# Register fills, gather order and a split last stretch in a routed two-layer kernel

**Profile.** The page is one execution under the profiler, slowest core; times in us unless marked ns, Lnnn a source line. Parts: engine busy times, 40 slices in busy tenths (PEclk is TensorE's granted clock), DMA queues, the critical chain, the costliest instruction groups (busy, mean ns, idle before and its releaser), DMA issues.

```text
span 207.4 us, 3153 instructions
## 1 busy us (share of the span) xinstructions
PE 186.3 (90%) x1059; PEld 158.7 (77%) x1059; DVE 107.3 (52%) x241; ACT 78.1 (38%) x138; POOL 92.6 (45%) x116
## 2 busy tenths in 40 slices
PE   4783399798999999999999999999999999999950
PEld 1641388686888888888888888888888888888840
DVE  3752348769568789888898834231121112111150
ACT  2333256558343646343434344323223232323210
POOL 6665810053065756646464732265523422243233
PEclk9999589999999999999999999999999999999995
DMA  5336195000000000000000000000000000000002
GB/s 171 111 77 227 30 260 179 0 2 0 5 0 0 3 0 0 0 3 0 0 0 3 0 2 0 3 25 25 25 28 0 0 0 0 3 0 0 0 25 76
DMA packets 6781, 6.67 MB, mean 32 GB/s; under 512 B 2928, under 2 KB 6000, under 8 KB 6768
## 3 DMA queue, kind: packets, MB, share of 16 engines
q1 hardware_dynamic: 6000, 4.40, 7.1%
q0 software_dynamic: 768, 2.10, 3.4%
HBM read 5.44 MB, written 1.05 MB: 31 GB/s over the span
## 4 chain that ended last, share of the span: by engine, by line
PE 83%; DVE 5%; DMA 4%; POOL 3%; issue 2%; DVEq 1%; POOLq 1%; ACT 1%; ACTq 0%
PE bank L395 44%; PE bank L522 22%; PE bank L442 4%; PE bank L466 4%; DMA x_sb<-in_x,src 4%; PE bank L488 3%; PE bank L499 2%; POOL out_x L303 1%; POOL x_sb L297 1%; PE bank L454 1%; PE bank L404 1%; PE bank L431 1%; DVEq L190 1%; DVE d_pk L833 1%; POOLq L38 1%
## 5 line engine op out<-in xcount | busy, mean ns | idle before, releaser
L329 POOL TENSOR_TENSOR prod_lo<-prod,prod_hi 128x512 fp32r<-128x512 f32 x31 | 40.4, 1303 | 61.5 <-ACT prod_hi L630 61.5
L395 PE MATMUL bank<-hT_hi,wgu_hi 128*128 128x512 f32 x128 | 51.4, 401 | 0.4 <-DVE hT_lo L801 0.4
L991 DVE TENSOR_TENSOR prod<-act_sb,bank 128x512 f32<-128x512 f32 x31 | 21.3, 686 | 57.3 <-PE bank L395 57.2
L395 PE MATMUL bank<-hT_hi,wgu_lo 128*128 128x512 f32 x128 | 50.6, 396 | 0.0
L395 PE MATMUL bank<-hT_lo,wgu_hi 128*128 128x512 f32 x128 | 50.5, 395 | 0.0
L691 ACT ACTIVATE act_sb<-bank 128x512 f32<-128x512 f32 x32 | 19.2, 599 | 41.9 <-PE bank L395 41.9
L522 PE MATMUL bank<-wd_hi,prod_hi 128*128 128x256 f32 x128 | 33.0, 291 | 0.0
L522 PE MATMUL bank<-wd_lo,prod_hi 128*128 128x256 f32 x128 | 31.9, 281 | 0.0
L630 ACT ACTIVATE prod_hi<-prod 128x512 fp32r<-128x512 f32 (+1 forms) x33 | 20.3, 619 | 28.4 <-DVE prod L991 27.0
L395 PEld LDWEIGHTS bank<-hT_hi,wgu_lo 128*128 128x128 f32 x128 | 24.1, 188 | 5.8
L395 PEld LDWEIGHTS bank<-hT_hi,wgu_hi 128*128 128x128 f32 x128 | 24.1, 188 | 5.4 <-DVE hT_lo L801 0.8
(11 more groups left out here) (101 smaller groups left out, 221.6 us busy)
## 6 DMA issues: line engine op xcount, KB each, us to landing
ctx_sb<-in_ctx SPq DMA_DIRECT2D x2, 512.0 KB, 4.3
d_pk<-in_L_ffn_down_W_packed SPq DMA_DIRECT2D x1, 1024.0 KB, 5.6
gu_pk<-in_L_ffn_gate_W_packed SPq DMA_DIRECT2D x1, 512.0 KB, 6.5
gu_pk<-in_L_ffn_up_W_packed SPq DMA_DIRECT2D x1, 512.0 KB, 7.5
gu_pk<-in_L_ffn_gate_W_packed SPq DMA_DIRECT2D x1, 384.0 KB, 3.1
gu_pk<-in_L_ffn_up_W_packed SPq DMA_DIRECT2D x1, 384.0 KB, 4.7
gu_pk<-in_L_ffn_gate_W_packed SPq DMA_DIRECT2D x1, 128.0 KB, 4.5
gu_pk<-in_L_ffn_up_W_packed SPq DMA_DIRECT2D x1, 128.0 KB, 4.4
```

The costliest lines, as they stand in the source:

```text
L329: nc.gpsimd.tensor_tensor(prod_lo[:, 1 - u, :], prod_sb[1 - u][:, :], prod_hi[:, 1 - u, :].bitcast(fp32), ALU.subtract).then_inc(i_lo_ok, 1)
L395: mm = nc.tensor.matmul(psum, w, m, start=first and n == 0, stop=last and n == 3 * len(terms) - 1, skip_group_check=True)
L991: tt(prod_sb[1 - u][:, :], act_sb[:, u, :], ps_up[u][:, :], ALU.mult).then_inc(inter_ready, 1)
```

**Timings so far.**

| | us |
|---|---|
| median of 3 runs (208.96 to 210.23) | 209.33 |
| the profiled execution's own time | 209.52 |
| its span in the profile | 207.4 |
| TensorE (PE) busy | 186.3 (90%) |
| VectorE (DVE) busy | 107.3 (52%) |
| ScalarE (ACT) busy | 78.1 (38%) |
| GpSimd (POOL) busy | 92.6 (45%) |

**Computes.**

```python
x = x + where(expert_ids == e, (silu(h @ C[e].T) * (h @ C[e].T)) @ C[e].T)   # h = layernorm(x), C = ctx as 4 x 256 x 256
h = layernorm(x)
x = x + (gelu_tanh(h @ Wg.T) * (h @ Wu.T)) @ Wd.T      # Wg, Wu: 2048 x 256, Wd: 256 x 2048, all dequantised
```

**Patch.** On ScalarE and VectorE the register fills (`tile_number`) are spread over other places of the lists. The first gated product stands ahead of the statistics of tiles 3 and 4, one gather moves ahead of an `inv_std`, and the first large load of codes waits for six gathered tiles instead of four. On GpSimd the second gate and up dequantisation moves ahead of the first down dequantisation; on VectorE the second down decode moves behind the first multiplication of the second layer; two copies on ScalarE change places. In the second half of the second layer the last four n-tiles are taken for 256 tokens at a time: first the four for tokens 512 to 767, then the four for tokens 768 to 1023, and the residual and the scatter of the first two tiles stand between. In this stretch the low part is taken on VectorE instead of GpSimd.

```diff
...
 NT = N // P
+SPLIT = 4
+WHOLE = 2 * NT - SPLIT
 NPAIR = NT // 2
...
+        def split_step(s):
+            half, n = (s - WHOLE) // SPLIT, WHOLE + (s - WHOLE) % SPLIT
+            first = CHUNK // 2 if s in (WHOLE + SPLIT, WHOLE + SPLIT + 1) else 0
+            return half, n, slice(first, first + CHUNK // 2)
         def items(s):
...
             load_scales(0, 0, EARLY)
-            sp.wait_ge(s_x[3], 16)
+            for j in range(6):
+                sp.wait_ge(s_x[j], 16)
             load_codes(1, EARLY, NPAIR // 2)
-            for j in range(CT, TT):
+            for j in range(6, TT):
                 sp.wait_ge(s_x[j], 16)
...
-            def dequant_gu(g):
+            def dequant_gu(g, reused=False):
...
                 for m in range(2):
+                    if reused:
+                        pool.wait_ge(w_ps, m + 1)
                     nc.gpsimd.tensor_tensor(
...
                     shift_scales(gu_sc[:, m, first:end, :].rearrange("p g b -> p (g b)"))
-                pool.wait_ge(scales_ok, 5 if part else 2)
+                pool.wait_ge(scales_ok, 4 if part else 2)
...
             gather(3)
+            gather(4)
             inv_std(1)
-            gather(4)
             gather(5)
...
             inv_std(4)
-            inv_std(5)
+            shift_gu_scales(1, EARLY, NPAIR)
+            dequant_gu(1, True)
             pool.wait_ge(s_dsc, 16)
             shift_scales(d_sc[:, :, :].rearrange("p h b -> p (h b)"))
-            pool.wait_ge(scales_ok, 3)
+            pool.wait_ge(scales_ok, 5)
             dequant_d(0)
+            inv_std(5)
             inv_std(6)
-            shift_gu_scales(1, EARLY, NPAIR)
-            dequant_gu(1)
             for t in range(NPAIR):
...
                 scatter(n - NT)
-            with pool.Fori((NT + CT) // 2, NT - 1) as t:
+            with pool.Fori((NT + CT) // 2, WHOLE // 2) as t:
                 for u in range(2):
                     lo_inter(2 * t + u, u)
-            lo_inter(2 * NT - 2, 0)
             for j in range(CT, TT):
...
-            def last_down():
-                for pair in range(2):
-                    pe.wait_ge(i_hi_ok, 2 * NT + pair)
-                    for j in (2 * pair, 2 * pair + 1):
-                        out_tile(2 * NT - 1, j, wd_hi, prod_hi, start=False, stop=False)
-                        out_tile(2 * NT - 1, j, wd_lo, prod_hi, start=False, stop=False)
-                for pair in range(2):
-                    pe.wait_ge(last_lo_ok, pair + 1)
-                    for j in (2 * pair, 2 * pair + 1):
-                        out_tile(2 * NT - 1, j, wd_hi, prod_lo, start=False, stop=True).then_inc(o_ready, 1)
+            def split_gate_up(s):
+                half, n, _ = split_step(s)
+                i = n % NT
+                tokens = slice(CHUNK + half * CHUNK // 2, CHUNK + (half + 1) * CHUNK // 2)
+                for m, (psum, ready) in enumerate(((ps_gate, gate_ready), (ps_up, up_ready))):
+                    products(psum[n % 2][:, 0:CHUNK // 2],
+                             [(wgu_hi[:, m, kt, i * P:(i + 1) * P], wgu_lo[:, m, kt, i * P:(i + 1) * P],
+                               hT_hi[:, kt, tokens], hT_lo[:, kt, tokens]) for kt in range(KT)]
+                             ).then_inc(ready, 1)
+            def split_tile(s, j, w, term, stop=False):
+                half, n, cols = split_step(s)
+                i, first = n % NT, cols.start + j % 2 * P
+                return nc.tensor.matmul(out_psum(1, j), term[:, 1 - n % 2, first:first + P], w[:, i * D:(i + 1) * D],
+                                        start=False, stop=stop, skip_group_check=True)
+            def split_down(s, j):
+                pe.wait_ge(i_hi_ok, s + 1)
+                split_tile(s, j, wd_hi, prod_hi)
+                split_tile(s, j, wd_lo, prod_hi)
+                pe.wait_ge(last_lo_ok, s - WHOLE + 1)
+                mm = split_tile(s, j, wd_hi, prod_lo, stop=s % SPLIT == SPLIT - 1)
+                if s % SPLIT == SPLIT - 1:
+                    mm.then_inc(o_ready, 1)
...
             pe.wait_ge(h_lo_ok, 2 * KT)
-            for n in range(NT, 2 * NT):
+            for n in range(NT, WHOLE):
                 gate_up(n)
                 down(n - 1)
-            last_down()
+            a, b = WHOLE, WHOLE + SPLIT
+            split_gate_up(a)
+            down(WHOLE - 1)
+            for s in range(a + 1, b + 1):
+                split_gate_up(s)
+                split_down(s - 1, 0)
+                split_down(s - 1, 1)
+            for s in range(b + 1, b + SPLIT):
+                split_gate_up(s)
+                split_down(s - 1, 2)
+            split_down(b, 3)
+            split_down(b + 1, 3)
+            split_down(b + 3, 2)
+            split_down(b + 2, 3)
+            split_down(b + 3, 3)
...
-            def last_item():
-                halves = [slice(h * CHUNK // 2, (h + 1) * CHUNK // 2) for h in range(2)]
-                gelu(2 * NT - 1, 1)
-                for h, cols in enumerate(halves):
-                    act.wait_ge(inter_ready, 2 * NT + h)
-                    hi_part(prod_hi[:, 0, cols], prod_sb[0][:, cols]).then_inc(i_hi_ok, 1)
+            def split_inter(s):
+                _, n, cols = split_step(s)
+                u = n % 2
+                act.wait_ge(gate_ready, s + 1)
+                nc.scalar.activation(act_sb[:, u, 0:CHUNK // 2], ps_gate[u][:, 0:CHUNK // 2],
+                                     ACT.Gelu_apprx_tanh).then_inc(gelu_ready, 1)
+                act.wait_ge(inter_ready, s + 1)
+                hi_part(prod_hi[:, 1 - u, cols], prod_sb[1 - u][:, 0:CHUNK // 2]).then_inc(i_hi_ok, 1)
...
             code = act.value_load(item_code[0:1, 0:1], min_val=0, max_val=E ** ITEMS - 1)
-            copy_c(0, 0)
-            copy_c(0, 1)
-            tile = [tile_number(nc.scalar, code, i) for i in range(CT)]
-            copy_c(1, 0)
-            copy_c(1, 1)
+            tile = [0]
+            for half in range(2):
+                for kt in range(KT):
+                    copy_c(half, kt)
+                    n = len(tile)
+                    tile += [tile_number(nc.scalar, code, i) for i in (n, n + 1)]
             normalise_item(0)
+            tile += [tile_number(nc.scalar, code, i) for i in range(len(tile), ITEMS)]
             copy_item_h(0)
-            tile += [tile_number(nc.scalar, code, i) for i in range(CT, ITEMS)]
             normalise_item(1)
...
             silu(3)
+            copy_item_a(3)
             copy_item_h(4)
-            copy_item_a(3)
             normalise_item(9)
...
             hi_inter(NT + 1, 1)
-            with act.Fori(NPAIR + 1, 2 * NPAIR - 1) as t:
+            with act.Fori(NPAIR + 1, WHOLE // 2) as t:
                 for u in range(2):
...
                     hi_inter(2 * t + u, u)
-            gelu(2 * NT - 2, 0)
-            hi_inter(2 * NT - 2, 0)
-            last_item()
+            for s in range(WHOLE, WHOLE + 2 * SPLIT):
+                split_inter(s)
...
             ln_stats(0)
-            tile = [tile_number(nc.vector, code, i) for i in range(CT)]
+            tile = [tile_number(nc.vector, code, i) for i in range(3)]
             ln_shift(0)
...
             ln_shift(1)
+            tile += [tile_number(nc.vector, code, i) for i in range(3, 5)]
+            gated(0)
             ln_stats(2)
-            tile += [tile_number(nc.vector, code, i) for i in range(CT, ITEMS)]
-            gated(0)
             ln_shift(2)
             ln_stats(3)
+            tile += [tile_number(nc.vector, code, i) for i in range(5, ITEMS)]
             gated(1)
...
             ln_shift(6)
-            dve.wait_ge(d_nat_ok, 1)
-            decode_d(1)
             for kt, psum in enumerate((ps_h, ps_w)):
...
                         lo_h(1, kt, psum)
-                elif not first:
+                else:
                     decode_d(t + 1)
...
-            def last_item():
-                halves = [slice(h * CHUNK // 2, (h + 1) * CHUNK // 2) for h in range(2)]
-                dve.wait_ge(gelu_ready, 2 * NT)
-                dve.wait_ge(up_ready, 2 * NT)
-                for cols in halves:
-                    tt(prod_sb[0][:, cols], act_sb[:, 1, cols], ps_up[1][:, cols], ALU.mult).then_inc(inter_ready, 1)
-                for h, cols in enumerate(halves):
-                    dve.wait_ge(i_hi_ok, 2 * NT + h)
-                    lo_part(prod_lo[:, 0, cols], prod_sb[0][:, cols], prod_hi[:, 0, cols]).then_inc(last_lo_ok, 1)
-            def residual2(c):
-                for j in range(CT):
-                    t = CT * c + j
-                    dve.wait_ge(o_ready, t + 1 if c else t // 2 * 2 + 2)
-                    tt(x_tiles[:, t, :], x_tiles[:, t, :], out_psum(c, j),
-                       ALU.add).then_inc(res_ready, 1)
+            def split_multiply(s):
+                _, n, cols = split_step(s)
+                u = n % 2
+                dve.wait_ge(gelu_ready, s + 1)
+                dve.wait_ge(up_ready, s + 1)
```

(23 more changed lines are left out.)

**Estimate beforehand.** TensorE, busy 186.3 of the 207.4 us span, was taken to wait in the routed first layer and at the end. Sum: 209.3 - 4.5 (head) - 2.9 (tail) = 201.9 us, range 199.5 to 205.2.

**Outcome.** The kernel now needs 4.4% less time.

The changed kernel takes 200.29 us (median of 4 runs, 200.25 to 200.31) where the kernel before takes 209.44 us (4 runs) beside it: 0.9559 of the time, 95% interval 0.9529 to 0.9589, so 9.15 us less. The forecast was 201.9 us, 199.5 to 205.2.

A forecast was written before the change was run, and what follows sets the result against it.

The forecast's parts named there:

- First gated product ahead of the fills: Routed first layer: with fills spread and this product ahead of the statistics, it starts at 17 instead of 23.50, over 6 us earlier.
- Second gated product: First layer: behind statistics of tiles 5 and 6, whose gather meets the weight load, and six fills; at 25, 3.5 us earlier.
- a slow stretch: First layer, before the second gated product: a second pause of TensorE there may cost slow running; no size given.
- the head: First layer and hand-over to the second: all gains there together, less what is given back, about 4.5 us.
- Swapped copy and the decode off the chain: Further down from the first layer: copy about 0.6 us sooner, decode leaving the chain 0.7 us; 0.3 us allowed back.
- The end: After TensorE's last products: two of four residuals and scatters go early, 3.2 us less 0.3 us; about 2.9 us.
- the last quarter: Split end of the kernel: a wait on it costs 0.3 us of the 3.2 us gained there.
- The way to no gain: Second gated product held until 28.5, eight short steps each stalling TensorE 0.4 us: 209.0 us; chance of within 1% 0.05.

**Why the prediction was right, and which terms were mis-sized.**

The main cause of the 9.15 us is in the first layer. Before, VectorE waited 3.55 us for a gathered tile, then took its statistics, then filled registers for 2.76 us, all ahead of the first gated product. The tile's gather was issued late, at 15.52, and landed 4.3 us later, beside a load of packed weights; in the changed kernel it is issued at 13.59 and lands after 3.0 us. TensorE stood still for 5.37 us, and its granted clock fell to 0.50. The change takes both waits out of the way of the first gated product, and the first product of the second layer starts at 43.65 us instead of 50.47. Without the split end, the rest of the change alone took 203.22 us, 0.9643 of the time before: 6.2 us less by the times, 7.5 by the ratio, which compares with a kernel before that was itself 1.1 us slower beside that run.

- **First gated product ahead of the fills.** Forecast at 17 us, measured at 17.18. Right. But this step does not carry most of the gain: with VectorE's old order alone put back the kernel took 202.31 us, 2.0 us more, while putting the weight load and the gather back together cost 4.3 us (204.60) although the first gated product stayed at 17.00. By the ratios the two are 0.9 and 3.4 us. The prediction began with the fills; the runs show the moved load and gather as the larger part, since they also set the statistics, the normalised tiles and the second gated product behind them. No run put only the load or only the gather back, or only ScalarE's fills.
- **Second gated product.** Forecast at 25 us, 3.5 us earlier; it came at 23.14, 5.38 us earlier. This is the mis-sized term. The prediction let the gather of tiles 5 and 6 meet the weight load; in the trace the load is issued only at 19.02 and the statistics run at 19.60 without a wait. It also allowed that another pause of TensorE might cost a slow stretch. None came: the granted clock reads 1.00 throughout the first layer. Holding the clock alone, with idle products in the pause of the kernel before, brought the second layer 1.9 us forward, so some 2 us of the head's gain are the clock; the rest is put down to the wait itself and the shorter list behind it.
- **Swapped copy and the decode off the chain.** Forecast 1.3 us, with 0.3 us back. From the second gated product to the second layer the traces show 20.51 us instead of 21.95, so 1.44 us, and 0.22 us back later. The sum is near, but that these two edits make it is not shown: they were not run apart, and with VectorE's order, the load and the gather all put back, but the copy and the decode left as changed, the same stretch took 21.03 us, a gain of 0.9.
- **The end.** Forecast 2.9 us. The traces give 2.20 us inside the spans; with the end alone undone the kernel took 2.9 us more by the times and 1.8 by the ratios. The mechanism holds: with the split kept but the two early residuals moved behind the last product, the kernel took 202.35 us, 2.1 us more. Within the spans the term was set too high. The prediction put the last scatter at 200.7, 1.3 us behind the first of the kernel before's four residuals (199.38); in the changed kernel it starts 1.95 us behind the first residual that is left (193.08 to 195.03), because residual and hand-over take 0.70 us before the first of two scatters. The 0.3 us allowed for the last quarter was right: that residual comes 0.30 us later after the start of the last four n-tiles (18.30 us against 18.00). TensorE needs 0.2 us more for the halved blocks (eight of 1.42 us against four of 2.79), and its last twelve products take 1.89 us where twelve of that width took 1.44, in part behind that residual.
- **The way to no gain.** Neither half happened. The second gated product was not held, and the short steps did not stall TensorE, except in that last quarter.

Head 4.5 us forecast against 6.6 in the traces, end 2.9 against 2.2, and some 0.4 us outside the spans that no term covered: the total was 1.6 us short. That it came so near is in part luck, as the two errors go opposite ways.

**What to carry to other kernels.**

Where two waits stand in series on one engine (a late transfer, then register work), ask what each one still holds when the other is gone: putting back the register work alone cost 2.0 us here, and the late transfer alone 4.3, and the transfer mattered more because everything behind it also hangs on it. Before a bulk load is issued, look which small gathers on the chain it will run beside. At the end of a kernel, have some output finished before the last product: splitting the work was worth 0.9 us at most (nothing by the ratios) until two of four scatters left early, which brought 2.1.

**What the runs showed of the hardware that was not expected.**

A kernel whose clock falls can scatter widely. With VectorE's order, the load and the gather put back, four runs took 203.99 to 206.93 us, at mean granted clocks of 0.985 to 0.972; the changed kernel, whose clock read 1.00 up to 193 us, stayed within 0.06 us. That the length of the slow stretch makes this spread is not shown, as only one of the four runs has a trace.

The first step of the decode that was moved took 0.39 us in the kernel before (at 46.12) and 1.37 us in its new place; its second step, 1.23 us before, now takes 0.43. The timeline of after:

```profile
50.59 1.29 POOL L339 TENSOR_TENSOR prod_lo<-prod,prod_hi 128x512 fp32r<-128x512 f32 x1 [10.65 <-ACT prod_hi L667]
50.66 1.37 DVE L944 TENSOR_SCALAR code_hi<-d_pk 128x256 uint16<-128x256 uint16 x1
52.06 0.43 DVE L946 SCALAR_TENSOR_TENSOR code_lh<-d_pk,code_hi 128x256 uint16<-128x256 uint16 x1
```

The first step begins just after GpSimd's subtraction and ends 0.15 us after that one ends, at 51.88. The Trainium skill ("SBUF — State Buffer", Who interferes with whom) says that VectorE in a two-port mode and GpSimd share a pair of ports, and that whichever issues first has it for its whole instruction while the other blocks; this timeline agrees. The 0.22 us given back in the first half lies behind this place, but no run took the decode out of it.
